# Delta stage: half as many first-level V products from a packed lower factor, and second-level Y products behind both turns of keys

## The diff under test

GpSimd copies the even 16-column blocks of `nl` (64 of 128 columns) into a packed tile `ne`, in two halves. The first-level V product uses `ne` as its weights: one product per unit instead of two, with the two units of a pair on the two halves of the PSUM partitions. V is half as large, and so is the masked copy. `X16` is filled to match, by 8 transfers instead of 4. In the order, `y2` goes from ahead of `a0` to behind `keys0`, which on TensorE puts it behind `keys1` and `keys0` instead of between them.

```diff
-    order = np.concatenate([np.arange(32 * q, 32 * q + 32) for q in KEPT])
+    order = 32 * np.array(KEPT)[r % HALF // BLK]
...
-qsq0+ ... keys1+ silu3+ tapc2+ ds0++ y2++ a0++ conv_r5+ xa0++ keys0+ scatx++ loadwo+++ m2++
+qsq0+ ... keys1+ silu3+ tapc2+ ds0++ a0++ conv_r5+ xa0++ keys0+ y2++ scatx++ loadwo+++ m2++
 m1++ nscal+ gram0+ tapa5+ silu2+ v4++ tapb5+ a2++ y1++ xb0++ ds1++ keys_r1+ ...
...
-dexp2+ nl1+ gath+ ds2++ nl2+ gram3+ ... oz1++ nl3+ dl1++ ...
+dexp2+ nl1+ gath+ even0+ ds2++ nl2+ gram3+ ... oz1++ nl3+ even1+ dl1++ ...
...
+        ne = sb("ne", [P, NU, HALF])
-        V = [sb(f"V{i}", [P, HU, HALF]) for i in range(2)]
+        V = [sb(f"V{i}", [P, HU // 2, HALF]) for i in range(2)]
...
         def above(g, l):
+            if l == 0:
+                return ne[:, g]
...
             def scatx(at):
-                for j in range(0, NB, 2):
-                    rows, cols = slice(kept(j), kept(j) + BLK), slice(j * BLK, (j + 1) * BLK)
-                    sp.dma_start(X16[rows, :, cols], blocks[1][j].rearrange("u r j -> r u j")).then_inc(s_X, 16)
+                for side in range(2):
+                    for i, q in enumerate(KEPT):
+                        rows, cols = rows_of(side, i * BLK, BLK), slice(2 * q * BLK, (2 * q + 1) * BLK)
+                        sp.dma_start(X16[rows, side::2, cols],
+                                     blocks[1][2 * q, side::2].rearrange("u r j -> r u j")).then_inc(s_X, 16)
...
+            def even(at, h):
+                pool.wait_ge(s_nl[0], 2 * at.PH + h + 1)
+                pool.wait_ge(s_nl[1], 2 * at.PH + h + 1)
+                wait(pool, s_Vp[h], 3 * at.PH - 2)
+                pool.tensor_copy(ne[:, half(h)].rearrange("p u (m s) -> p u m s", s=BLK),
+                                 nl[:, half(h)].rearrange("p u (m s) -> p u m s", s=32)[:, :, :, 0:BLK]
+                                 ).then_inc(s_even[h], 1)
...
             def m(at, lh):            # VectorE, first level
-                dve.tensor_tensor(V[h][:].rearrange("p u (m s) -> p u m s", s=s), pairs(h, s), over(mask, 1, HU),
-                                  ALU.mult).then_inc(s_V[h], 1)
+                dve.tensor_tensor(V[h][:].rearrange("p u (m s) -> p u m s", s=s), sides(h, s),
+                                  over(mask, 1, HU // 2), ALU.mult).then_inc(s_V[h], 1)
...
             def v(at, lh):            # TensorE
+                    pe.wait_ge(s_even[h], at.H + 1)
                 for u in range(HU):
-                    if l:
-                        mm = pe.matmul(sides(h, s)[rows_of(u % 2, 0, HALF), u // 2], above(g, l), right, ...)
-                    else:
-                        for side in range(2):
-                            to = rows_of(side, 0, HALF)
-                            mm = pe.matmul(pairs(h, s)[to, u], nl[:, g, to], right, start=True, stop=True)
+                    mm = pe.matmul(sides(h, s)[rows_of(u % 2, 0, HALF), u // 2], above(g, l), right, ...)
...
             def y(at, lh):            # TensorE, first level
-                    pe.wait_ge(s_X, 16 * NB // 2 * (at.H + 1))
+                    pe.wait_ge(s_X, 16 * NB * (at.H + 1))
...
-                            mm = pe.matmul(pairs(h, s)[to, u].rearrange("p m s -> p (m s)"), X16[:, g, to], V[h][:, u],
+                            mm = pe.matmul(pairs(h, s)[to, u].rearrange("p m s -> p (m s)"), X16[:, g, to],
+                                           V[h][:, u // 2],
```

More of the change, by code:

```diff
@@ L334 @@
 conv_r3+ tapc0+ queries0+ silu0+ tapa3+ v0++ tapb3+ yz+ conv_r2+ v1++ tapa2+ dexp0+ y0++ project_r3+++ m0++
-qsq0+ conv5+ gap3+ tapc3+ v2++ dexp1+ tapb2+ keys1+ silu3+ tapc2+ ds0++ y2++ a0++ conv_r5+ xa0++ keys0+ scatx++ loadwo+++ m2++
+qsq0+ conv5+ gap3+ tapc3+ v2++ dexp1+ tapb2+ keys1+ silu3+ tapc2+ ds0++ a0++ conv_r5+ xa0++ keys0+ y2++ scatx++ loadwo+++ m2++
 m1++ nscal+ gram0+ tapa5+ silu2+ v4++ tapb5+ a2++ y1++ xb0++ ds1++ keys_r1+ tapc5+ y4++ a1++ queries1+ keys_r0+ row2+
@@ L338 @@
 loadw++ o0++ m3++ corev0++ output0++ tapc4+ dl0++ mt1+ gram1+ rhs1++ ksq1+ recall1++ am3++ mt2+ gram2+ conv_r4+ nl0+ v5++
-dexp2+ nl1+ gath+ ds2++ nl2+ gram3+ dexp3+ mt3+ solve1++ a3++ at1+ recallq1++ oz1++ nl3+ dl1++ conv6+ xb1++ m5++
+dexp2+ nl1+ gath+ even0+ ds2++ nl2+ gram3+ dexp3+ mt3+ solve1++ a3++ at1+ recallq1++ oz1++ nl3+ even1+ dl1++ conv6+ xb1++ m5++
 update1++ st1++ factor1++ row0 at2+ square0++ conv7+ tapa7+ silu4+ y5++ rhs2++ corev1++ recall2++ silu5+ o1++
@@ L460, in phase_delta @@
             sem(n) for n in ("blocks", "L", "lane", "TT", "x", "y", "X", "Y", "yz"))
-        s_Vp, s_V, s_Yp, s_merged, s_xa, s_xb = ([sem(f"{n}{i}") for i in range(2)]
-                                                 for n in ("Vp", "V", "Yp", "merged", "xa", "xb"))
+        s_Vp, s_V, s_Yp, s_merged, s_xa, s_xb, s_even = ([sem(f"{n}{i}") for i in range(2)]
+                                                         for n in ("Vp", "V", "Yp", "merged", "xa", "xb", "even"))
         s_KS, s_QS, s_r, s_qs = (sem(n) for n in ("KS", "QS", "r", "qs"))
@@ L750, in corev @@
                 pool.tensor_tensor(core[:], core[:], over(fac[:], 2, DH), ALU.mult).then_inc(s_core, 1)
-            run(pool, {"am": am, "nscal": nscal, "gap": gap, "yz": yz, "ds": ds_,
+            run(pool, {"am": am, "nscal": nscal, "gap": gap, "yz": yz, "even": even, "ds": ds_,
                        "factor": factor, "oz": oz, "corev": corev})
@@ L836, in m @@
                     act.wait_ge(s_Vp[h], 3 * at.H + l + 1)
-                    act.activation(V[h][:, 0:HU // 2], flat_sides(h), ACT.Copy).then_inc(s_V[h], 1)
+                    act.activation(V[h][:], flat_sides(h), ACT.Copy).then_inc(s_V[h], 1)
             def a_mid(at, h):
@@ L1180, in v @@
                     right = odd(Y[at.s][:, g:g + 1], s)[:, 0]
-                    if l:
-                        mm = pe.matmul(sides(h, s)[rows_of(u % 2, 0, HALF), u // 2], above(g, l), right,
-                                       start=True, stop=True)
-                    else:
-                        for side in range(2):
-                            to = rows_of(side, 0, HALF)
-                            mm = pe.matmul(pairs(h, s)[to, u], nl[:, g, to], right, start=True, stop=True)
+                    mm = pe.matmul(sides(h, s)[rows_of(u % 2, 0, HALF), u // 2], above(g, l), right,
+                                   start=True, stop=True)
                 mm.then_inc(s_Vp[h], 1)
```

## The computation

```python
# two layers: x += delta_rule(norm(x)); x += moe(norm(x)); x += attn(norm(x)); x += moe(norm(x))
def step(St, inp):                       # gated delta rule, 32 value heads, 512 tokens, 2 batches
    q_t, k_t, v_t, g_t, b_t = inp
    St = St * jnp.exp(g_t)[..., None, None]
    v_old = jnp.einsum('bhk,bhkv->bhv', k_t, St)
    delta = (v_t - v_old) * b_t[..., None]
    St = St + k_t[..., None] * delta[:, :, None, :]
    return St, jnp.einsum('bhk,bhkv->bhv', q_t, St)
```

## Where the time went without the edit

| | |
|---|---|
| median of 3 runs | 1501.79 us (1500.82 to 1502.82) |
| profiled execution | 1502.76 us, span 1501.0 us |
| TensorE (PE) busy | 1394.7 us, 93% |
| VectorE (DVE) busy | 1092.6 us, 73% |
| ScalarE (ACT) busy | 795.3 us, 53% |
| GpSimd (POOL) busy | 751.6 us, 50% |

### Its profile

How to read it: one execution, slowest core, us unless ns; L and a number is a source line. 1 busy time by engine, 2 the same in 40 slices (tenths; PEclk the granted TensorE clock), 3 DMA queues, 4 the chain that set the end, 5 groups by cost and what they waited for, 6 DMA issues and landing times. The chain is left out here.

```text
span 1501.0 us, 30933 instructions
## 1 busy us (share of the span) xinstructions
PE 1394.7 (93%) x10224; PEld 1024.7 (68%) x10224; DVE 1092.6 (73%) x2693; ACT 795.3 (53%) x2335; POOL 751.6 (50%) x1035
## 2 busy tenths in 40 slices
PE   3679999999999999999999999998799889988996
PEld 2347787787877777778777787777655455556674
DVE  4579789897898978989789898896454556744445
ACT  0647757677586775867758677574311035521121
POOL 0536666756667567575675756754500022324132
PEclk9999999999999999999999999999999999997999
DMA  1220211202122021221221212201011092001413
GB/s 42 82 69 23 56 33 49 73 23 56 34 53 68 22 57 40 45 70 22 56 45 48 62 23 56 41 23 21 1 67 42 11 343 67 2 1 53 138 53 116
DMA packets 128652, 82.14 MB, mean 55 GB/s; under 512 B 92304, under 2 KB 110992, under 8 KB 128496
## 3 DMA queue, kind: packets, MB, share of 16 engines
q1 hardware_dynamic: 125152, 72.93, 17.9%
q0 software_dynamic: 2256, 6.18, 1.2%
q10 hardware_dynamic: 1088, 1.05, 0.2%
HBM read 62.38 MB, written 17.74 MB: 53 GB/s over the span
## 5 line engine op out<-in xcount | busy, mean ns | idle before, releaser
L903 DVE SCALAR_TENSOR_TENSOR dr_acc<-dr_pp,dr_wh,dr_acc 128x509 f32<-128x509 f32 (+2 forms) x384 | 277.7, 744 | 67.9 <-ACT dr_acc L763 61.9
L1122 PE MATMUL dr_pp<-xnT,dr_wh 128*128 128x512 f32 x512 | 240.5, 603 | 12.1 <-DMA dr_wh<-in_w_head 5.4
L718 POOL TENSOR_TENSOR dr_ds<-dr_dl,dr_hs 128x512 f32<-128x512 f32 x48 | 50.6, 1054 | 226.9 <-ACT dr_dl L866 226.9
L1122 PEld LDWEIGHTS dr_pp<-xnT,dr_wh 128*128 128x128 f32 x512 | 93.4, 192 | 95.5 <-issue 75.7
L763 ACT ACTIVATE dr_acc<-dr_pp,dr_wh 128x512 f32<-128x512 f32 x128 | 86.4, 691 | 104.8 <-PE dr_pp L1122 99.1
L1277 PE MATMUL dr_pp<-dr_wo,xn 128*128 128x256 f32 x512 | 123.0, 384 | 4.1 <-issue 4.1
L1154 PE MATMUL dr_pp<-dr_wh,xnT 128*128 128x256 f32 x512 | 119.0, 381 | 0.0
L1277 PEld LDWEIGHTS dr_pp<-dr_wo,xn 128*128 128x128 f32 x512 | 94.5, 192 | 21.7 <-issue 11.4
L1154 PEld LDWEIGHTS dr_pp<-dr_wh,xnT 128*128 128x128 f32 x512 | 95.5, 191 | 12.8 <-issue 1.0
L730 POOL TENSOR_TENSOR xn<-xn,dr_zs 128x512 f32<-128x512 f32 x64 | 81.6, 1274 | 43.9 <-DVE xn L1097 43.9
L874 ACT ACTIVATE xn<-xn 128x128 f32<-128x128 f32 x256 | 75.9, 305 | 39.7 <-DVE xn L1097 37.5
(11 more groups left out here) (291 smaller groups left out, 3606.1 us busy)
## 6 DMA issues: line engine op xcount, KB each, us to landing
dr_rows<-gt_rows SPq DMA_DIRECT2D x64, 256.0 KB, 3.8
dr_wh<-in_w_head SPq DMA_DIRECT2D x16, 776.0 KB, 5.9
ex_w<-in_moe SPq DMA_DIRECT2D x18, 608.0 KB, 13.0
dr_wo<-in_w_out SPq DMA_DIRECT2D x16, 256.0 KB, 2.8
dr_sorted_x<-ex_zero SPq DMA_DIRECT2D x1, 3999.0 KB, 30.0
so_xt<-dr_sorted_x SPq DMA_DIRECT2D x3, 1032.0 KB, 10.6
m_w<-in_moe SPq DMA_DIRECT2D x8, 384.0 KB, 3.1
dr_blocks_l<-dr_nl SPq DMA_DIRECT2D x128, 16.0 KB, 1.7
```

What stands on the lines that cost most here:

```text
L903: ins = dve.scalar_tensor_tensor(acc[q][:, back:], flat(ps)[:, 0:S - back], wh[at.ps][:, col:col + 1], acc[q][:, back:], ALU.mult, ALU.add)
L1122: mm = pe.matmul(flat(ps), wh[at.ps][:, w0:w0 + P], k.xnT[:, kt, b * S:(b + 1) * S], start=(kt == 0), stop=(kt == KT - 1))
```

## Timing with the edit

The kernel now needs 0.89% more time.

Median 1514.61 us (1513.48 to 1518.02, 4 runs) against 1501.69 us (1500.82 to 1502.82, 4 runs) of the kernel before: +12.9 us, ratio 1.0089, 95% interval 1.0072 to 1.0107.

A forecast was written before the change was run, and what follows sets the result against it. TensorE's in-order queue was taken as the limit in the delta stage, busy 198.58 of 200 us. Loss 0.92 minus gain 0.77 gave +0.15 us per head, +2.4 us over 16 heads: 1504 us, range 1493 to 1510.

The forecast's parts named there:

- the gain at the V products: First-level V products in the delta stage: halving them and the masked copy starts Y 0.77 us earlier per head.
- that all of this gain stays: Per-head sum on TensorE: the 0.77 us gain counted in full against the 0.92 us loss, leaving +0.15 us.
- the case that the turn does not wait for the SiLU: Second turn of keys on TensorE: were it not to wait for ScalarE's second key SiLU, 1489 us.
- the loss at the second turn: Second-level Y product behind the second turn of keys, which waits for ScalarE's SiLU: 0.92 us later per head.
- GpSimd's copies: Two added GpSimd copies of some 1 us per head, said to fit mostly into GpSimd's idle time.
- its worst case: Late merge and second GpSimd copy, just ahead of the output factors, stall later products another 0.3 us per head: 1509 us.
- The four additional transfers into `X16`: Four more transfers per head, said to land before they are needed; no time counted.

## Afterwards

### Why the prediction was wrong

The forecast was no change: 1504 us, from 0.77 us per head gained at the first-level V products and 0.92 lost where the second-level Y product goes behind the second turn of keys (four transposes on TensorE). The time was 1514.61 us, outside the range of 1493 to 1510.

**The main cause: the order move.** The second turn of keys needs ScalarE's second key SiLU; put ahead of the second-level Y product, it makes TensorE's queue wait for that SiLU, 0.83 us per head in the changed kernel, and the merge, the transposes and the third-level product follow late. The move put into the kernel before, alone, took 1517.53 us against 1501.23. The packing alone, with the old order, took 1496.62. With both parts in, and only that SiLU put earlier in ScalarE's order, the kernel took 1500.30 us and the turn did not wait.

**Right: the gain at the V products.** Forecast was that the first-level Y products start 0.77 us earlier, since the halved masked copy on VectorE bounds them and not only the halved V products. The copy started 0.73 us behind the first V product and took 0.42 us, and the second V product came 0.73 us earlier in every head but the first and the last (4.21 us behind the first V product instead of 4.94).

**Wrong, and the failed step: that all of this gain stays.** The sum credited the gain of 0.77 in full and counted the loss as in the old trace, as if ScalarE's chain moved along with TensorE. It did not. ScalarE's work ahead (two table loads among it) starts no earlier. Of the 0.54 us that ScalarE had waited there for TensorE, 0.12 stay as a gap between two operations, so its V copy and the SiLU came only 0.43 us earlier when TensorE came 0.73 earlier. The missing 0.30 came back as a wait. Without the order move most of it does so too: with the packing alone the second-level Y product waited 0.22 us for ScalarE's V copy, and the head gained 0.35 us instead of 0.73 (0.14 of the rest is the price of GpSimd's copy, told below). And the forecast had 1489 us for the case that the turn does not wait for the SiLU; with the SiLU put earlier it did not wait, and the time was 1500.30. Timed apart, the two parts nearly add up: -0.35 and +1.09 are +0.74 us per head, against +0.81 together. So both terms were mis-sized, and that they act on each other accounts for 0.07 us.

**Right in mechanism, wrong in size: the loss at the second turn.** Forecast was 0.92 us per head; in the changed kernel it was 1.26 up to the third V product and 0.13 more up to the third Y product, 1.39 together. 0.30 of that is the wait just told. The rest is that even without the packing the move cost 1.09 us per head rather than 0.92 (63.44 us per head against 62.35): the turn began 0.15 us behind the SiLU and the Y product 0.56 behind the turn, where the sum had about 0.1 and 0.42. The 0.42 was the length of the turn's weight loads. They took 0.42 with the move alone too, but the weight loads of the Y product began 0.17 us behind their end, and the trace names no engine that they waited for:

```profile
365.98 0.42 PEld L1137 LDWEIGHTS dr_pp<-cst,dr_kq 128*128 128x128 f32 x4 [0.72 <-issue]
366.56 0.55 PEld L1202 LDWEIGHTS dr_pI<-dr_V,dr_X 128*64 128x64 f32 x16 [0.17 <-issue]
```

**Put at nothing, and not free: GpSimd's copies.** The forecast was that they fit mostly into GpSimd's idle time. They do, but idle time of GpSimd is not the price. The second copy (0.62 us) ran beside a VectorE operation of 128x8 elements, which took 0.51 us instead of 0.17 and ended as the copy did; VectorE's next step of the convolution, and with it the value transposes on TensorE, came later. With the copy moved to a later place the operation took 0.17 us, and the last stretch of each head went from 52.41 back to 52.26 us: 0.15 us per head, 2.4 us in all. The forecast had a loss from that copy only as its worst case, and by way of the output factors.

The corrected sum: -0.73 + 1.26 + 0.13 + 0.15 = +0.81 us per head, times 16 heads 13.0 us; 12.9 were measured. Of the 0.66 us per head that the forecast of +0.15 missed, 0.30 are the gain that ScalarE could not follow, 0.17 the larger loss of the move, 0.15 the copy and 0.04 the smaller gain.

The four additional transfers into `X16` did no harm in the heads from the second to the fifteenth, as forecast: there the first-level Y product is released by VectorE's masked copy and not by a transfer. In the first and the last head of the changed kernel it did wait for a transfer, 0.81 and 1.72 us, where the kernel before shows no such wait. That is small beside the loss in all heads.

### What to carry to other kernels

When one step of a tight in-order queue is made shorter, find for each later wait which engine releases it and how long that engine itself waited before: a gain passes only as far as that slack reaches (0.43 of 0.73 us here, out of a wait of 0.54), and what is beyond it turns up as a new wait. Before a stage is moved ahead of another, compare the end of what it needs with the start of what it passes: here the SiLU ended 0.43 us after the Y product had already started (362.85 against 362.42). Two parts of one change should be timed apart; here one measured -4.6 us (with an interval that just reaches no change) and the other +16.3.

### What was not expected of the hardware

A small VectorE operation with both inputs in SBUF was held up until a GpSimd copy ended. The 128x8 product that takes 0.17 us alone took 0.51 beside the copy of 394.40 to 395.02 us, and ended at 395.05. The Trainium skill has such a conflict: by "SBUF — State Buffer", section "Who interferes with whom", a VectorE instruction with two SBUF inputs contends with a GpSimd instruction that reads SBUF, over a port pair that the section calls an exclusive lock. This case's trace agrees in that row; beside the first copy (388.88 us, 0.60 us long, in the run with the second copy later) the VectorE operation that ran was a sum with one input in PSUM, and took its usual 0.68 us.

The delay led to a second one. Pushed back, a later 128x8 operation of VectorE with both inputs in SBUF began behind the start of a GpSimd product and ended with it:

```profile
396.91 1.04 POOL L764 TENSOR_TENSOR xn<-xn,dr_fac 128x512 f32<-128x512 f32 x1
397.01 0.96 DVE L1020 TENSOR_TENSOR dr_T<-dr_L,dr_tmp 128x8 f32<-128x8 f32 x1
```

In the kernel before it began 0.02 us ahead of that product (393.55 against 393.57) and took 0.16 us. These 0.80 us cost TensorE nothing that its timeline shows: the 0.15 us are already complete where the products behind the value transposes start (396.25 us, 1.48 us behind the start of the output product at 394.77, against 1.33 with the copy later).
